# Four attention and scan edits in one kernel: sixteen context buffers, key requests moved, scores by halves, and a skip product on VectorE with its sums on TensorE

## The chip, the core and the metric

The kernel runs on one core of a Trainium2 chip. The metric is the device time of one execution in microseconds (us). The core's engines run side by side and wait for each other by semaphores: TensorE (PE, with its weight loads shown apart as PEld), VectorE (DVE), ScalarE (ACT), GpSimd (POOL) and SyncE (SP), which here does nothing but issue DMA requests, in order.

## The reference, cut to what matters

Two layers run over a sequence of T = 2048 rows of 256 columns. Only two parts are touched by the change.

Attention, 16 heads of width 16:

```python
q, k, v = split_heads(x @ Wq), split_heads(x @ Wk), split_heads(x @ Wv)
ctx = local_attention(q, k, v)              # each block of 128 queries sees 256 keys
idx = [0] + top_k(norm(q), 62) + [T - 1]    # 64 rows of each head
g_ctx = softmax(q[idx] @ k.T / 4) @ v       # those rows see all 2048 keys
ctx = ctx.at[idx].set(g_ctx)
```

A Mamba-2 scan in 16 chunks of 128 rows, 64 heads of width 8, 8 groups:

```python
y = Y_diag + Y_off + D * x        # within a chunk, from the state, and the skip product
out = (y * silu(z)) @ out_proj
```

## The kernel before, in words

The program is a row of blocks, and no engine enters a block before all have left the last: `project` (0 to 87 us of the profiled span), `local_attention` (to 272), `global_attention` (to 333), a mixture of experts, `state_inputs`, `scan` (790 to 1071) and a tail of matrix products. Every order is written out by hand: each engine's instructions stand in the order of its code, and SP's requests in the order of its loop.

`project` works in 16 tiles of 128 rows. SP writes each tile's queries and values to DRAM (L215, L217), and of every second tile the split keys and queries (L223). Between them it issues `first_stacks` (L191): requests that read the first head group back into the stacks `qst` and `kst`, one quarter of the columns at a time (`first_in[q]`), 12 requests to a quarter. Quarters 0 and 1 are read here.

`local_attention` takes 64 steps, 16 blocks for each of four head groups (N = 64). A step's work is spread over the next ones: scores on PE (L767), the largest score on DVE (L648), a correction row through POOL, PE and ACT, transposed scores (L786), exp on ACT, values (L799), a transposition (L813), and on DVE the division into a context buffer `cx` (L637), of which there are CR = 4. SP writes it out (L521), and DVE waits for the write of four steps earlier. SP first issues the values of a head group (L501), quarters 2 and 3 (24 requests), then, step by step, the context writes mixed with the next head group's stacks and values. Beside this DVE runs a search for the 64 rows: 23 steps over the norms, whose finds SP sends through `cand` (L535) at step 14, and 23 steps over `cand` (L674) from step 17. At the end SP waits for the last transposed scores and issues 12 requests for the key stacks of head groups 2 and 3 of the next block, and the block ends when the contexts are written.

`global_attention` has four head groups of two head pairs each. A pair's scores are eight 64x512 products into one 128x2048 bank set `psS` (L961); DVE takes the largest (L913); POOL splits it in two parts (L888, L890); PE turns the parts to rows (L973); ACT copies those below the stacked queries (L936); PE makes the transposed scores by head and half (L985 to L988) for exp on ACT (L944); `values` (L1000) and `turn` (L1008) follow, DVE divides, and POOL scatters the four heads by indirect DMA (L896). POOL's order is: parts of pairs 0 to 3, scatter 0, parts of 4 and 5, scatter 1, and so on.

`scan` takes 16 chunks of 8 steps. A step n: PE makes decay differences two steps ahead (`difference`, L2281), ACT takes exp (L2246), DVE multiplies by the masked products (L2184), PE sums within the chunk into `Yd` (`within`, L2326) in halves, two and three steps later. Once in a chunk come the transpositions (L2263, L2270), the states (L2304, L2158, L2166, L2234), products from the state (`from_state`, L2312, into `Yo`), the next chunk's products (L2293), copied by ACT (L2225) and masked by POOL (L2109). The end of a chunk: DVE writes `gain * Yo` over the chunk's B columns (L2190) and adds `Yd` (`combine`, L2174); POOL has multiplied x by the skip weights (L2118), adds it (L2124) and multiplies by z (L2126).

```python
pool.tensor_tensor(x, x, skip, ALU.mult)                      # L2118, once a chunk
pool.tensor_tensor(y, y, xc[:, 0:XT, cols(c)], ALU.add)       # L2124
pool.tensor_tensor(z[:, :, cols(c)], z[:, :, cols(c)], y, ALU.mult)   # L2126
```

## Time and profile before

| | us |
|---|---|
| median of 3 runs | 1451.25 |
| lowest and highest | 1446.64, 1452.29 |
| the profiled execution, its own time | 1447.58 |
| its span in the trace | 1445.9 |
| PE busy | 1200.4 (83%) |
| DVE busy | 773.8 (54%) |
| ACT busy | 596.5 (41%) |
| POOL busy | 284.4 (20%) |

The busy shares are averages over blocks with different limits, so each block is read by itself: by the timeline of one engine, whose rows give start, duration, engine, line and operation, and in square brackets how long the engine had sat idle before the row and what it had waited for. An xN row merges N instructions that stood together, and its duration runs from the first's start to the last's end.

### The profile page before, as it was taken

The page shows a single profiled execution, that of the slowest core. Times are in us where ns is not written, and L with a number is a line of the kernel's source. Part 1 is how long each engine was busy: PE and PEld are TensorE (multiplying, and loading weights), DVE is VectorE, ACT ScalarE, POOL GpSimd, SP SyncE. Part 2 cuts the span into 40 slices and gives each one's busy share as a digit, 9 for nine tenths or more (in the row PEclk, how much of TensorE's full clock was granted, in tenths as well). Part 3 has the DMA queues.
Part 4 walks back from the last instruction along what each step waited for, and adds up shares of the span by engine and source line. Part 5 has one row for each costly group of instructions (what it writes and reads, how often), then busy time and mean ns, then how long its engine had stood idle before and what let it go on. Part 6 is the DMA issues. An engine that isn't in the chain of part 4 may idle for free. (4 is left out here: it accounts for less than half of the span.)

```text
span 1445.9 us, 23123 instructions
## 1 busy us (share of the span) xinstructions
PE 1200.4 (83%) x8647; PEld 724.8 (50%) x8648; DVE 773.8 (54%) x1423; ACT 596.5 (41%) x984; POOL 284.4 (20%) x403
## 2 busy tenths in 40 slices
PE   6965899572999999468895778777769999999998
PEld 5833566351555666223342444444447455555557
DVE  5764877335331111269698788888866931111114
ACT  2443788343311222164786666666634311111112
POOL 5620273051160000212000233333320000000000
PEclk9976999685899999778997999999989999999999
DMA  4768444307710111320300111111133200000001
GB/s 146 233 183 195 103 106 113 94 5 276 259 59 19 44 44 44 109 87 10 55 0 19 40 36 36 43 36 44 36 87 98 64 0 0 0 1 0 0 0 58
DMA packets 100340, 100.67 MB, mean 70 GB/s; under 512 B 27998, under 2 KB 81790, under 8 KB 100238
## 3 DMA queue, kind: packets, MB, share of 16 engines
q1 hardware_dynamic: 97166, 94.93, 22.9%
q0 software_dynamic: 3072, 4.36, 1.1%
q8 instruction: 67, 1.10, 0.3%
q14 instruction: 35, 0.29, 0.1%
HBM read 69.58 MB, written 29.28 MB: 68 GB/s over the span
## 5 line engine op out<-in xcount | busy, mean ns | idle before, releaser
L2184 DVE SCALAR_TENSOR_TENSOR y<-y,sc_CBm 128x1024 f32<-128x1024 f32 x86 | 125.7, 1478 | 33.6 <-ACT y L2246 33.3
L2705 ACT ACTIVATE tl_gelu<-tl_G 128x512 f32<-128x512 f32 x64 | 38.2, 597 | 248.1 <-PE tl_U L2756 248.1
L2281 PE MATMUL sc_D<-x 128*128 128x512 bf16 x256 | 77.2, 384 | 66.3 <-ACT y L2246 36.2
L2756 PE MATMUL tl_U<-tl_xT,tl_w1T 128*128 128x512 f32 x256 | 120.3, 592 | 0.0
L2756 PE MATMUL tl_G<-tl_xT,tl_w1T 128*128 128x512 f32 x256 | 120.3, 592 | 0.0
L1995 PE MATMUL si_B<-si_xnT,si_wT 128*128 128x512 f32 x256 | 115.4, 611 | 5.0 <-ACT ss_z L1926 4.4
L2558 DVE SCALAR_TENSOR_TENSOR ss_z<-tl_gelu,tl_U 128x512 f32<-128x512 f32 x32 | 22.0, 687 | 136.9 <-ACT tl_gelu L2705 136.9
L2246 ACT ACTIVATE y<-sc_D 128x1024 f32<-128x1024 f32 x86 | 85.3, 1036 | 7.3 <-PE sc_Yd L2326 7.1
L648 DVE TENSOR_REDUCE loc_nmax<-loc_psS 128x2 f32<-128x512 f32 (+1 forms) x128 | 79.6, 663 | 11.3 <-PE loc_psS L767 11.1
L1995 PEld LDWEIGHTS si_B<-si_xnT,si_wT 128*128 128x128 f32 x256 | 49.4, 196 | 71.7 <-issue 60.4
L1510 PE MATMUL ex_bank<-ex_wgu,ex_xnT 128*128 x184 | 82.9, 593 | 0.6 <-ACT ex_xnT L1395 0.6
L2756 PEld LDWEIGHTS tl_U<-tl_xT,tl_w1T 128*128 128x128 f32 x256 | 48.6, 190 | 61.2 <-issue 61.2
L1333 DVE TENSOR_TENSOR ex_xnT<-ex_silus,ex_bank 128x512 f32<-128x512 f32 x23 | 15.8, 688 | 109.4 <-ACT ex_silus L1410 109.4
L2184 DVE SCALAR_TENSOR_TENSOR sc_exm<-sc_exm,sc_CBm 128x1024 f32<-128x1024 f32 x42 | 64.0, 1536 | 13.5 <-ACT sc_exm L2246 13.4
L2756 PEld LDWEIGHTS tl_G<-tl_xT,tl_w1T 128*128 128x128 f32 x256 | 48.3, 190 | 39.4 <-issue 36.7
L740 ACT ACTIVATE loc_probs<-loc_psX 128x1024 f32<-128x1024 f32 x64 | 65.5, 1023 | 4.9 <-PE loc_psX L786 3.5
L732 ACT ACTIVATE qst<-loc_psM 32x512 bf16<-32x512 f32 x64 | 37.7, 589 | 62.6 <-PE loc_psM L776 62.3
L2558 DVE SCALAR_TENSOR_TENSOR tl_hid<-tl_gelu,tl_U 128x512 f32<-128x512 f32 x32 | 21.9, 683 | 72.6 <-ACT tl_gelu L2705 72.6
L2773 PE MATMUL tl_O<-tl_w2T,tl_hid 128*128 128x256 f32 x256 | 60.6, 379 | 0.1
L2281 PEld LDWEIGHTS sc_D<-x 128*128 128x128 bf16 x256 | 17.9, 97 | 83.0 <-issue 78.0
L2326 PE MATMUL sc_Yd<-y,sc_Xm 128*32 128x128 f32 x1376 | 55.8, 282 | 2.7 <-DVE ss_xc L2174 1.5
L2773 PE MATMUL tl_O<-tl_w2T,ss_z 128*128 128x256 f32 x256 | 58.0, 379 | 0.0
(367 smaller groups left out, 2377.6 us busy)
## 6 DMA issues: line engine op xcount, KB each, us to landing
ex_wgu<-in_L_ffn_gate_up_proj SPq DMA_DIRECT2D x8, 1024.0 KB, 14.0
qst<-rest_qk SPq DMA_DIRECT2D x30, 256.0 KB, 4.5
kst<-rest_qk SPq DMA_DIRECT2D x30, 256.0 KB, 4.4
rest_qk<-proj_parts SPq DMA_DIRECT2D x24, 256.0 KB, 3.3
vall<-rest_v SPq DMA_DIRECT2D x4, 1088.0 KB, 8.8
rest_v<-proj_vrow SPq DMA_DIRECT2D x16, 256.0 KB, 2.2
ex_wd<-in_L_ffn_down_proj SPq DMA_DIRECT2D x8, 512.0 KB, 12.3
sc_gain<-rest_rep SPq DMA_DIRECT2D x16, 256.0 KB
```

The costliest lines, as they stand in the source:

```text
L648: dve.tensor_reduce(out=nmax[:, s, 2 * p:2 * p + 2], in_=psS[(2 * n + p) % 3][:, :, lo:hi], axis=AX.X, op=ALU.max, negate=True).then_inc(m ...
L740: act.activation(probs[:, n % 2, :, :, :], psX[:, :, :, :], ACT.Exp, scale=HD ** -0.5).then_inc(exp_done, 1)
L1510: mm = pe.matmul(banks[2 * v + half][:, :], xsT[:, v, c, :], wgu[:, bass.ds(e, 1), c, half * FI:(half + 1) * FI] .rearrange("p e n -> p (e ...
L1995: mm = pe.matmul(B[k % 4][:, :], wT[:, c, w0:w0 + P], xnT[:, c, q * 512:(q + 1) * 512], start=(c == 0), stop=(c == CT - 1))
L2184: dve.scalar_tensor_tensor(out=EX[n % ER], in0=EX[n % ER], scalar=1.0, in1=CBm[:, u, s % 2, s // 2, :].unsqueeze(1).to_broadcast([P, GV, P ...
L2246: act.activation(EX[n % ER].rearrange("p h n -> p (h n)"), D0[n % 2][:, :, :].rearrange("p a n -> p (a n)"), ACT.Exp).then_inc(exp_done, 1)
L2281: mm = pe.matmul(D0[n % 2][:, k, :], dl[:, c % 2, s, :], dm[:, n % DR, 4 * k:4 * k + 4, :], start=True, stop=True)
L2326: mm = pe.matmul(Yd[32 * q:32 * q + 32, m, :], Xm[:, c % 2, w0:w0 + 32], EX[n % ER][:, 4 * (q % 2) + j, :], start=(j == 0), stop=(j == 3), ...
L2558: dve.scalar_tensor_tensor(out=hid[q % 2][:, j, :], in0=gelu[:, n % 2, :], scalar=FP4_SCALE, in1=U[n % 2][:, :], op0=ALU.mult, op1=ALU.mul ...
L2705: act.activation(gelu[:, n % 2, :], G[n % 2][:, :], ACT.Gelu_apprx_tanh).then_inc(gelu_ready, 1)
L2756: mm = pe.matmul(bank[:, :], w1T[:, i, c, j * P:(j + 1) * P], xT[:, q % 2, c, :], start=(c == 0), stop=(c == CT - 1))
L2773: mm = pe.matmul(O[t % 2][:, 0:H], hid[q % 2][:, k, (j // 4) * P:(j // 4 + 1) * P], w2T[:, k, :], start=(k == 0), stop=(k == MT - 1))
```

## The change

1. `local_attention` has CR = 16 context buffers and 16 semaphores for them.
2. The 12 requests for quarter 1 leave `project` and stand in `local_attention` ahead of those for quarters 2 and 3. The 12 requests for the stacks of head groups 2 and 3 leave the end of `local_attention` and open SP's part of `global_attention`.
3. `psS` becomes two halves of 128x1024. DVE reduces each half and takes the smaller of the two negated results; PE fills a half as soon as the last pair's same half has been reduced. `rows` of a group's first pair stands ahead of the last group's `values`, `rows` of its second pair ahead of the next group's scores, and ACT's copies move with them.
4. In the scan DVE makes the skip product (`skipped`, after step 5); PE adds `gain * Yo` and `D * x` into `Yd` by two products with the identity matrix ahead of each first half of `within`; DVE multiplies z by `Yd` (`combine`), and POOL keeps only the masks.

```diff
-                    if QT < t <= 3 * QT:
+                    if QT < t <= 2 * QT:
                         first_stacks((t - 1) // QT - 1, (t - 1) % QT)
...
-        CR = 4
+        CR = 16
...
-                for q in range(NQ // 2, NQ):
+                for q in range(1, NQ):
...
                 sp.wait_ge(x_done, N)
-                for k in range(len(COMBOS)):
-                    load_stack(sp, kst[:, 1, :, :], kq[:, 1, heads_of(2), :, :], 1, T, HALF, g.glo_in[2], [k])
-                for k in range(len(COMBOS)):
-                    load_stack(sp, qst[:, 1, :, :], kq[:, 1, heads_of(3), :, :], 1, T, 0, g.glo_in[3], [k])
...
             def _(sp):
+                kq = g.qk_dram.rearrange("i (m h d) t -> i m h d t", m=2, d=HD)
+                for hg in (2, 3):
+                    load_stack(sp, keys(hg), kq[:, 1, hg * HG:(hg + 1) * HG, :, :], 1, T, 0, g.glo_in[hg])
...
-                    dve.wait_ge(scored, m + 1)
-                    dve.tensor_reduce(out=nmax[:, m:m + 1], in_=psS[:, :], axis=AX.X, op=ALU.max,
-                                      negate=True).then_inc(maxed, 1)
+                    for b in range(HALVES):
+                        dve.wait_ge(scored, HALVES * m + b + 1)
+                        dve.tensor_reduce(out=nhalf[:, m, b:b + 1], in_=psS[b][:, :], axis=AX.X, op=ALU.max,
+                                          negate=True).then_inc(half_maxed, 1)
+                    dve.wait_ge(half_maxed, HALVES * (m + 1))
+                    dve.tensor_tensor(nmax[:, m:m + 1], nhalf[:, m, 0:1], nhalf[:, m, 1:2], ALU.min).then_inc(maxed, 1)
...
+                rows(0, 0)
                 for hg in range(NG):
-                    rows(hg, 0)
                     transposed(hg, 0, 0)
...
+                    rows(hg, 1)
                     if hg + 1 < NG:
                         scores(hg + 1, 0)
-                    rows(hg, 1)
...
                         scores(hg + 1, 1)
+                        rows(hg + 1, 0)
                     values(hg)
...
-                    y = xc[:, XT:2 * XT, cols(c)]
-                    dve.tensor_tensor(y, y, Yd[:, :, :], ALU.add).then_inc(comb, 1)
+                    dve.tensor_tensor(z[:, :, cols(c)], z[:, :, cols(c)], Yd[:, :, :], ALU.mult).then_inc(comb, 1)
+
+                def skipped(c):
+
+                    x = xc[:, 0:XT, cols(c)]
+                    dve.wait_ge(t_done, c + 1)
+                    dve.wait_ge(skip_in, 16 * (c + 1))
+                    dve.tensor_tensor(x, x, skip, ALU.mult).then_inc(dx_ready, 1)
...
+                        if s == 5 and c + 1 < NC:
+                            skipped(c + 1)
...
-                        if c and m == 0:
-                            pe.wait_ge(comb, c)
+                        if m == 0:
+                            if c:
+                                pe.wait_ge(comb, c)
+                            pe.wait_ge(dx_ready, c + 1)
+                            pe.wait_ge(yo_used, c + 1)
+                        for part in (m, XT + m):
+                            pe.matmul(Yd[:, m, :], g.ident[:, :], xc[:, part, cols(c)], start=(part == m), stop=False,
+                                      skip_group_check=True)
...
```

SP's requests around the two places, before (-) and now (+), as a difference; `qst` and `kst` of 16x4x512 are one quarter, of 16x4x2048 a whole head group, `rest_c` is a context write and `glo_gcx` a row of the global block:

```order
 L135 DMA qst<-rest_qk 16x4x512 x6
 L135 DMA kst<-rest_qk 16x4x512 x6
+L135 DMA qst<-rest_qk 16x4x512 x6
+L135 DMA kst<-rest_qk 16x4x512 x6
 L135 DMA qst<-rest_qk 16x4x2048 x6
 L135 DMA kst<-rest_qk 16x4x2048 x6
```

```order
 L135 DMA gst<-rest_gq 16x16x64 x6
 L521 DMA rest_c<-loc_cx 128x64 x12
+L495 UNCONDITIONAL_BRANCH
+L859 UNCONDITIONAL_BRANCH
 L135 DMA kst<-rest_qk 16x4x2048 x6
 L135 DMA qst<-rest_qk 16x4x2048 x6
-L495 UNCONDITIONAL_BRANCH
-L862 UNCONDITIONAL_BRANCH
 L867 DMA rest_c<-glo_gcx 1x64 x8
```

In the first, twelve more requests stand ahead of the first context write. In the second, the branches at L495 and L862 (L859 now) are the change of block: the stack requests stood ahead of it and stand behind it.

PE in the global block, from the last scores of one head group to the first transposed scores of the next, before (`glo_psS` scores, `glo_psO` values, `glo_psM` rows, `glo_psX` transposed scores):

```order
L961 MATMUL glo_psS<-kst,gst 64x512 [waits glo_maxed]
L961 MATMUL glo_psS<-kst,gst 64x512 x7
L1000 MATMUL glo_psO<-glo_probs,vall 32x64 [waits glo_oT_copied,glo_exp_done]
L1000 MATMUL glo_psO<-glo_probs,vall 32x64 x63
L973 MATMUL glo_psM<-identb,glo_mparts 32x128 [waits glo_rows_copied,glo_split]
L985 MATMUL glo_psX<-gst,kst 64x64 [waits glo_exp_done,glo_rows_copied]
```

And now:

```order
L972 MATMUL glo_psS<-kst,gst 64x512 [waits glo_half_maxed]
L972 MATMUL glo_psS<-kst,gst 64x512 x3
L984 MATMUL glo_psM<-identb,glo_mparts 32x128 [waits glo_cx_ready,glo_rows_copied,glo_split]
L1011 MATMUL glo_psO<-glo_probs,vall 32x64 [waits glo_oT_copied,glo_exp_done]
L1011 MATMUL glo_psO<-glo_probs,vall 32x64 x63
L996 MATMUL glo_psX<-gst,kst 64x64 [waits glo_exp_done,glo_rows_copied]
```

The rows product, which waits for POOL's parts (`glo_split`), stood behind the values and stands ahead of them.

PE in the scan, from a chunk's transposition to the first half of the next products, before (`sc_D` differences, `sc_Yd` within, `sc_Yo` from the state):

```order
L2270 MATMUL sc_W<-ident,ss_xc 128x128 x4
L2281 MATMUL sc_D<-x 128x512 x2
L2326 MATMUL sc_Yd<-y,sc_Xm 32x128 x8
L2312 MATMUL sc_Yo<-ss_xc,sc_Sn 128x128 x2
L2281 MATMUL sc_D<-x 128x512 x2
```

And now:

```order
L2268 MATMUL sc_W<-ident,ss_xc 128x128 x4
L2279 MATMUL sc_D<-x 128x512 x2
L2324 MATMUL sc_Yd<-ss_xc,ident 128x128 x2
L2330 MATMUL sc_Yd<-y,sc_Xm 32x128 x8
L2310 MATMUL sc_Yo<-ss_xc,sc_Sn 128x128 x2
L2279 MATMUL sc_D<-x 128x512 x2
```

Two identity products stand ahead of the first half of `within`, in every second step.

## Rows read from the trace of the kernel before

**Rows 1.** SP's timeline to step 14: start us, us, engine, line, request.

```profile
81.99 2.05 SPq L223 DMA_DIRECT2D rest_qk<-proj_parts  x3
...
94.36 3.79 SPq L135 DMA_DIRECT2D kst<-rest_qk  x6
...
131.83 7.49 SPq L521 DMA_DIRECT2D rest_c<-loc_cx  x5
139.36 2.48 SPq L535 DMA_DIRECT2D loc_cand<-loc_vals  x4
```

**Rows 2.** Timeline of POOL, PE and DVE over the same stretch.

```profile
77.67 1.15 POOL L259 TENSOR_TENSOR proj_parts<-proj_rest,proj_parts 128x512 bf16<-128x512 f32 x1 [0.74 <-ACT proj_parts L357]
...
92.52 1.06 PE L767 MATMUL loc_psS<-kst,qst 96*128 96x256 bf16 x4
...
123.57 0.22 DVE L637 TENSOR_TENSOR loc_cx<-loc_psT,loc_rden 128x64 f32<-128x64 f32 x1 [11.50 <-DMA rest_c<-loc_cx]
...
149.71 0.41 DVE L674 MAX8 loc_top<-loc_cand 16x8 f32<-16x256 f32 x1
```

**Rows 3.** DMA view, 94.3:98.2, 139.3:147, 248:263.6: size, us to landing.

```profile
kst<-rest_qk SPq DMA_DIRECT2D x6, 64.0 KB, 2.3
...
loc_cand<-loc_vals SPq DMA_DIRECT2D x4, 4.0 KB, 1.7
...
rest_c<-loc_cx SPq DMA_DIRECT2D x12, 32.0 KB, 1.7
```

**Rows 4.** Stretches: us; busy PE, PEld, DVE, ACT, POOL; clock, DMA, GB/s.

```profile
124.00:143.50 19.50, 16.78 (x142) 10.14 (x146) 13.83 (x36) 8.31 (x14) 2.31 (x12) 0.50 0.70 172
```

**Rows 5.** Timeline of SP and PE, end of `local_attention`.

```profile
263.70 3.75 SPq L135 DMA_DIRECT2D kst<-rest_qk  x6
...
272.18 1.92 PE L961 MATMUL glo_psS<-kst,gst 96*64 96x512 bf16 x8 [9.34 <-PEq L495]
```

**Rows 6.** Timeline of PE and POOL in `global_attention`.

```profile
276.48 1.92 PE L961 MATMUL glo_psS<-kst,gst 96*64 96x512 bf16 x8 [2.38 <-DVE glo_nmax L913]
...
292.13 0.22 PE L985 MATMUL glo_psX<-gst,qst 128*64 128x64 bf16 x1 [0.59 <-ACT gst L936]
...
293.79 1.37 POOL L896 DMA_INDIRECT rest_c<-glo_gcx,places  x1 [2.25 <-DVE glo_gcx L926]
...
298.96 1.99 PE L1000 MATMUL glo_psO<-glo_probs,vall 128*32 128x64 f32 x128
...
300.23 0.21 POOL L890 TENSOR_TENSOR glo_mparts<-glo_nmax,glo_mparts 128x4 bf16<-128x4 f32 x1
...
301.59 0.22 PE L985 MATMUL glo_psX<-gst,kst 128*64 128x64 bf16 x1 [0.58 <-ACT gst L936]
```

**Rows 7.** Groups by line: busy us, mean ns, idle before, its enders.

```profile
L2281 PE MATMUL sc_D<-x 128*128 128x512 bf16 x256 | 77.2, 384 | 66.3 <-ACT y L2246 36.2 <-ACT sc_exm L2246 16.2 <-PEq L1639 13.9
```

**Rows 8.** Timeline of one chunk of the scan, PE, ACT, POOL and DVE.

```profile
908.09 0.71 PE L2312 MATMUL sc_Yo<-ss_xc,sc_Sn 128*128 128x128 f32 x4
908.64 0.59 PE L2281 MATMUL sc_D<-x 128*128 128x512 bf16 x2
...
915.04 1.08 ACT L2225 ACTIVATE sc_CBm<-sc_W 128x512 f32<-128x512 f32 x2 [1.93 <-PE sc_W L2293]
...
916.90 1.27 POOL L2118 TENSOR_TENSOR ss_xc<-ss_xc,sc_skip 128x512 f32<-128x512 f32 x1
917.15 2.11 DVE L2184 SCALAR_TENSOR_TENSOR y<-y,sc_CBm 128x1024 f32<-128x1024 f32 x1 [2.34 <-ACT y L2246]
917.19 0.59 PE L2281 MATMUL sc_D<-x 128*128 128x512 bf16 x2 [1.08 <-ACT y L2246]
...
919.78 1.21 DVE L2184 SCALAR_TENSOR_TENSOR y<-y,sc_CBm 128x1024 f32<-128x1024 f32 x1
...
934.06 0.59 PE L2281 MATMUL sc_D<-x 128*128 128x512 bf16 x2 [1.08 <-ACT sc_exm L2246]
```

**Rows 9.** Timeline of POOL, the last instruction of the scan.

```profile
1069.73 1.26 POOL L2126 TENSOR_TENSOR ss_z<-ss_z,ss_xc 128x512 f32<-128x512 f32 x1
```

More of the change, by code:

```diff
@@ L838, in global_attention @@
         nmax = sb("nmax", [P, NG * PAIRS])
+        nhalf = sb("nhalf", [P, NG * PAIRS, HALVES])
         zero = sb("zero", [P, HG])
@@ L844, in global_attention @@
         gcx = sb("gcx", [SLOTS, NG, HG, HD])
-        psS = pb("psS", [P, T])
+        psS = [pb(f"psS{b}", [P, T // HALVES]) for b in range(HALVES)]
         psX = [pb(f"psX{b}", [P, HS, SLOTS]) for b in range(HALVES)]
@@ L853, in global_attention @@
         swapped = [sem(f"swapped{hg}") for hg in range(NG)]
-        ends_out = sem("ends_out")
+        ends_out, half_maxed = sem("ends_out"), sem("half_maxed")
         def keys(hg):
@@ L931, in _, with rows @@
             def _(act):
+                def rows(m):
+                    act.wait_ge(rows_done, m + 1)
+                    act.activation(gst[PADROW:KALL, 2 * m:2 * m + 2, :],
+                                   psM[PADROW:KALL, 0:P].rearrange("p (h n) -> p h n", n=SLOTS),
+                                   ACT.Copy).then_inc(rows_copied, 1)
+                rows(0)
                 for hg in range(NG):
                     for s in range(PAIRS):
-                        m = hg * PAIRS + s
-                        act.wait_ge(rows_done, m + 1)
-                        act.activation(gst[PADROW:KALL, 2 * m:2 * m + 2, :],
-                                       psM[PADROW:KALL, 0:P].rearrange("p (h n) -> p h n", n=SLOTS),
-                                       ACT.Copy).then_inc(rows_copied, 1)
+                        if s:
+                            rows(hg * PAIRS + s)
                         for h in range(2 * s, 2 * s + 2):
@@ L945, in _ @@
                                                scale=HD ** -0.5).then_inc(exp_done, 1)
+                    if hg + 1 < NG:
+                        rows((hg + 1) * PAIRS)
                     act.wait_ge(pv_done, hg + 1)
@@ L956, in scores @@
                         pe.wait_ge(g.glo_in[hg], 16 * len(COMBOS))
-                    if m:
-                        pe.wait_ge(maxed, m)
-                    for k in range(T // 512):
-                        for h in range(2):
-                            mm = pe.matmul(psS[h * SLOTS:(h + 1) * SLOTS, k * 512:(k + 1) * 512],
-                                           gst[0:KS, 2 * m + h, :], keys(hg)[0:KS, 2 * s + h, k * 512:(k + 1) * 512],
-                                           start=True, stop=True)
-                    mm.then_inc(scored, 1)
+                    for b in range(HALVES):
+                        if m:
+                            pe.wait_ge(half_maxed, HALVES * (m - 1) + b + 1)
+                        for k in range(2):
+                            for h in range(2):
+                                at = b * (T // HALVES) + k * 512
+                                mm = pe.matmul(psS[b][h * SLOTS:(h + 1) * SLOTS, k * 512:(k + 1) * 512],
+                                               gst[0:KS, 2 * m + h, :], keys(hg)[0:KS, 2 * s + h, at:at + 512],
+                                               start=True, stop=True)
+                        mm.then_inc(scored, 1)
                 def rows(hg, s):
@@ L970, in rows @@
                         pe.wait_ge(rows_copied, m)
-                    if s and hg:
-                        pe.wait_ge(cx_ready, hg)
+                    if m > PAIRS:
+                        pe.wait_ge(cx_ready, hg if s else hg - 1)
                     pe.matmul(psM[PADROW:KALL, 0:P], mparts[:, m, :], g.identb[:, :],
@@ L2057, in scan @@
         (own, zeroed, tb_done, t_done, xm_ready, xd_ready, bt_ready, cb_done, cb_copied, cbm_ready, st_done, s_scaled,
-         st_used, sn_ready, yo_done, yo_used, diff_done, exp_done, m_ready, yd_done, comb, dx_ready, summed,
-         out_ready) = [sem(n) for n in (
+         st_used, sn_ready, yo_done, yo_used, diff_done, exp_done, m_ready, yd_done, comb, dx_ready) = [sem(n) for n in (
              "own", "zeroed", "tb_done", "t_done", "xm_ready", "xd_ready", "bt_ready", "cb_done", "cb_copied", "cbm_ready",
              "st_done", "s_scaled", "st_used", "sn_ready", "yo_done", "yo_used", "diff_done", "exp_done", "m_ready",
-             "yd_done", "comb", "dx_ready", "summed", "out_ready")]
+             "yd_done", "comb", "dx_ready")]
         gain_in, skip_in = sem("gain_in"), sem("skip_in")
@@ L2111, in causal @@
                                            channel_multiplier=-1).then_inc(cbm_ready, 1)
-                def skipped(c):
-                    x = xc[:, 0:XT, cols(c)]
-                    pool.wait_ge(t_done, c + 1)
-                    pool.wait_ge(skip_in, 16 * (c + 1))
-                    pool.tensor_tensor(x, x, skip, ALU.mult).then_inc(dx_ready, 1)
-                def gated(c):
-                    y = xc[:, XT:2 * XT, cols(c)]
-                    pool.wait_ge(comb, c + 1)
-                    pool.wait_ge(dx_ready, c + 1)
-                    pool.tensor_tensor(y, y, xc[:, 0:XT, cols(c)], ALU.add).then_inc(summed, 1)
-                    pool.wait_ge(summed, c + 1)
-                    pool.tensor_tensor(z[:, :, cols(c)], z[:, :, cols(c)], y, ALU.mult).then_inc(out_ready, 1)
-                causal(0)
-                skipped(0)
-                for c in range(NC):
-                    if c:
-                        gated(c - 1)
-                    if c + 1 < NC:
-                        causal(c + 1)
-                        skipped(c + 1)
-                gated(NC - 1)
+                for c in range(NC):
+                    causal(c)
             @block.vector
```

4 lines of the change are left out of this document (2 added, 2 removed).

## The prediction, made before the kernel ran

> **What bounds the kernel now.** Read the table of busy shares first: PE works 83% of the span, yet no engine is full in the blocks that the change touches, so each block is read from the row in which an engine sits idle longest, and from what ended it. I read SP's and POOL's timelines where `project` ends, DVE's in the first steps of `local_attention`, PE's at the change to `global_attention` and inside it, and then the groups by line and one chunk of the scan.
>
> End of `project`: POOL has the last split parts ready at 77.67 + 1.15 = 78.82 [rows 2], but SP issues their writes only at 81.99 [rows 1]. It is behind because the requests for quarter 1 stand between the writes. The block ends on SP.
>
> `local_attention`: SP is the late engine again. The 24 stack requests end with `kst` at 94.36 + 3.79 = 98.15 [rows 1]; DVE waits 11.50 us for a context write before it may fill its buffer again [rows 2]; SP has the writes out at 131.83, `cand` at 139.36 [rows 1], and the second search begins at 149.71 [rows 2]. Behind that, DVE has work for every step.
>
> Between the blocks PE stands still for 9.34 us [rows 5], most of it while SP issues twelve requests. In `global_attention` PE waits for the largest score, 2.38, and for ACT's rows, 0.59 [rows 6]; one head group takes 301.59 − 292.13 = 9.46 us.
>
> In the scan a chunk takes 934.06 − 917.19 = 16.87 us [rows 8]. The differences wait 36.2 + 16.2 = 52.4 us for ACT's exp [rows 7], 3.5 a chunk over 15 chunks. ACT waits in turn for buffers that DVE's multiplies free: these take 1.21 us, but 2.11 where POOL's `tensor_tensor` runs beside them [rows 8]. So it is a ring PE, ACT, DVE, with POOL slowing one link.
>
> **The change part by part**, against the profiled execution's own 1447.58 us (1.7 outside its span of 1445.9); the median of the runs is 3.7 above it.
>
> A. End of `project`. Twelve requests go; a `kst` six takes 3.79 [rows 1], so 0.63 each, 7.6 us in all, and SP's lag of 81.99 − 78.9 = 3.1 is smaller than that. The last writes go when POOL is done: **−3.1**. Nothing less, unless SP lags for another reason (0 is that end).
>
> B. First half of `local_attention`. The twelve requests now stand first in its queue, so everything behind them on SP is 7.6 later: `rest_c` of step 14 at 131.83 − 3.1 + 7.6 = 136.3 (SP's queue there is issue alone if no write is waited for). Five context writes at 0.6 and four `cand` at 2.48 in all [rows 1] make 141.8, and landing at 1.7 [rows 3] 143.5, with the gaps that sixteen buffers close about 143.1. The search began at 149.71, so −6.6, of which A is 3.1: **−3.5**. What goes is the 11.50 wait; what comes is a new one: the fourth block's scores, at 92.52 now [rows 2], need quarter 1, and this lands where quarter 2 did, 94.36 + 3.79 + 2.3 [rows 1, 3] = 100.45, less 3.1 = 97.3. PE wants it 3.1 before 92.52, at 89.4, so it stands some 8 us, with ACT and DVE behind it, but these 8 fit under the 11.50 that is gone. PE may come out of the new wait at its lower level, as it stood at a granted clock of 0.50 behind the old one, with 16.78 of 19.5 us busy [rows 4]: **+1.5**, between 0 (it is so today) and +4 (a quarter of those 16.78).
>
> C. Change of block. Twelve requests after 263.70, two times 3.75 [rows 5], keep the block open to 271.2. Without them it ends when the last context write has landed, 1.7 [rows 3] after 263.70, 265.4: **−5.9**. In the next block they stand first, 7.5 us long, and the head groups that need them come more than 15 us later.
>
> D. `global_attention`. The first head group gains about 2: half of the 2.38 wait, since scores refill one half while DVE reduces the other, and the 0.59 before 292.13 [rows 6]. But the rows of the next head group now stand ahead of the last one's values and need POOL's parts, which POOL makes only behind the scatter that starts at 293.79, ready at 300.23 + 0.21 = 300.44 [rows 6]. From 292.13 that is 8.3; rows (about 0.3) and values (1.99) follow, with a handover 10.7, against 9.46. PE has run out of other work 1.9 earlier. So +1.25 in each of two groups, +2.5; one more for a lower clock behind these waits (estimate; the bounds are 0 and +3): **+1.5**, between −3 (ACT and PE find the parts in time) and +5.
>
> E. Scan, 14 full periods. Off: POOL's three `tensor_tensor` a chunk, and with them the long multiplies, 0.90 each, two a chunk. On: a skip product on DVE, a 128x512 operation, half of a 1.21 multiply, about 0.65, where DVE idles 2.34 in one wait alone [rows 8]. On: eight identity products on PE, four pairs. A pair is the same four records as the two products from the state, whose next instruction starts 908.64 − 908.09 = 0.55 later, at most the 0.71 that they last [rows 8]; 2.2 us a chunk. No view of before shows one into an open `Yd`, so 0.55 is the nearest row; the ends are half of it and 0.71.
>
> The last link of a period is fixed: the next products end at 915.04, ACT copies them, takes exp, and PE starts at 917.19, 2.15 later [rows 8]. Before it lie 16.87 − 2.15 = 14.72, with 3.5 − 1.08 = 2.4 of waits. The waits go, three of the four pairs come, the fourth standing behind the products (1.65): 13.97 + 2.15 = 16.1. PE's work without a wait is 16.87 − 3.5 + 2.2 = 15.6. I take 15.87, between the two because the partial waits at 1.08 shrink but do not vanish: −1.0 a chunk, **−14**. Ends: with 0.71 a pair 14.72 − 2.4 + 2.13 + 2.15 = 16.6, −4; with half of 0.55 PE is at 14.5 and the chain at 15.3, −22.
>
> The Trainium skill ("FP8 and Floating Point Precision", section "TensorE Precision Notes") says that true FP32 takes four passes through the array. By it a 128-column product is, as an estimate, 512 columns at 2.4 GHz, 0.21 us, and the eight 1.7 a chunk in place of 2.2; the sum would be some 7 lower. The row has weight loads in it and decides.
>
> F. End of the scan. POOL's last multiply starts at 1069.73 and takes 1.26 [rows 9], behind an addition of 1.27 of the same kind [rows 8]; with the two handovers 2.7. Now DVE's combine is last. Two long multiplies of 0.90 in the last chunk go too: **−4.5** (−2.5 if they were covered).
>
> Sum: −3.1 − 3.5 + 1.5 − 5.9 + 1.5 − 14 − 4.5 = −28.0, so 1419.6, **1420 us**.
>
> **The rivals.**
>
> 1. *The identity products cost what they save.* Pairs of 0.71 and waits half left: E is −4 to 0, so 1430 to 1434. For it: PE has the least room in a chunk, 13.4 of 16.87 without a wait. Against: 3.5 us of waits have room for 2.2.
>
> 2. *SP falls further behind in `local_attention`.* The eight-microsecond stall carries through to the end: 10 us more, 1430. For it: SP's queue ends the blocks at both places. Against: SP has no wait in [rows 1] between requests that the stall would lengthen, since writes come later than blocks.
>
> 3. *DVE's multiplies stay long.* POOL was not what stretched them; then the ring keeps its 16.87, and the skip product adds 0.65 × 14 = +9: E turns from −14 to +9 and F to −2.5, so 1420 + 25 = 1445, no change. Against: in [rows 8] the 2.11 stands beside POOL's 1.27 at 916.90, and the next, with POOL idle, is 1.21. The Trainium skill ("Perfetto Trace Analysis", section "Optimizing Scalar/DVE Operations") notes that GpSimd and DVE share a read port, so that moving work between these two might not help. The rows agree on the sharing, but not on the conclusion, as most of the moved work goes to PE.
>
> 4. *Slower.* PE's waits do not shrink when work is put between them: exp sets the pace, each difference is issued only when exp has freed its bank, and the pairs stand ahead of `within`, whose end frees DVE's buffers. Then all 2.2 add to the 16.87, 14 × 2.2 = +31 in place of −14, and the rest keeps its −14: 1465. It decides from the point where the scan loses more than the 14 that the other terms give, 1.0 a chunk: when the waits take up less than 1.2 of the 2.2. Against: waits ended by ACT's exp are for ACT to be done, and ACT does nothing more than before.
>
> **How the numbers follow.** Forecast 0.75, rival 1 0.11, rival 2 0.05, rival 3 0.05, rival 4 0.04. A measurement can tell about 0.5%, 7 us, from no change. The forecast and rivals 1 and 2 are faster, 0.91 together; rival 3 is no change; rival 4 slower. The range: low with E at −22, D at −3 and a B of nothing added for the clock, 1420 − 8 − 4.5 − 1.5 = 1406; high with rival 1's 1434 and the upper end of D, +3.5, 1438.
>
> **What the changed profile would show.** A: SP's last `rest_qk` writes at about 79. B: a wait of about 8 us on PE at the fourth scores, ended by a `kst` DMA; no wait of DVE for `rest_c`; the search's second part at 143 less the shift at most. C: PE's wait at the block change 3 to 4 us, not 9.34. D: PE waiting 1.9 us for POOL ahead of the rows of the third and fourth head group. E: period 15.9, every multiply about 1.22, PE's waits for ACT under 1 us a chunk, pairs 0.55 apart. F: the scan's last instruction on DVE. I am wrong if the period is 16.6 or more with the pairs at 0.71 (rival 1), if multiplies of 2.1 stay though POOL has only its masks (rival 3), or if the waits on exp stand as they are beside the new pairs (rival 4); and in B if the search begins later than 147.

## The result, and the profile after

The changed kernel takes 1414.15 us (median of 4 runs, 1412.82 to 1415.02), against 1450.2 for the kernel before beside it: a ratio of 0.9753, 95% interval 0.9731 to 0.9775. Forecast were 1420 and a range of 1406 to 1438. The profiled execution took 1413.97 us, its span is 1412.2; against the 1447.58 of before it is 33.6 shorter, and the forecast sum was 28.0.

The first row of each block says where the time came from. From the trace before, PE's first local scores, POOL's first row behind the global block, PE's first difference of the scan and PE's first product behind it (timelines, columns as in [rows 1]):

```profile
88.08 1.76 PE L767 MATMUL loc_psS<-kst,qst 96*128 96x192 bf16 x8 [11.09 <-POOLq L583]
...
333.29 0.31 POOL L1123 MEMSET ex_zero<- 128x256 f32 x1 [4.48 <-POOLq L2833]
...
790.44 1.86 PE L2281 MATMUL sc_D<-x 128*128 128x512 bf16 x4 [13.90 <-PEq L1639]
...
1075.14 20.08 PE L2731 MATMUL tl_O<-tl_wT,ss_z 128*128 128x256 f32 x83 [7.65 <-DMA tl_wT<-in_L_attn_out_proj_w]
```

The same places in the trace after, and between them those that answer to [rows 1, 2, 5]: SP's last split parts, PE's new wait, `cand`, the second search, SP's last context writes and PE's first global scores:

```profile
79.10 1.58 SPq L223 DMA_DIRECT2D rest_qk<-proj_parts  x3
...
84.70 1.76 PE L763 MATMUL loc_psS<-kst,qst 96*128 96x192 bf16 x8 [7.45 <-POOLq L579]
...
96.00 1.04 PE L763 MATMUL loc_psS<-kst,qst 96*128 96x256 bf16 x4 [6.68 <-DMA kst<-rest_qk]
...
139.57 2.49 SPq L535 DMA_DIRECT2D loc_cand<-loc_vals  x4
...
143.18 0.42 DVE L670 MAX8 loc_top<-loc_cand 16x8 f32<-16x256 f32 x1 [8.53 <-DMA loc_cand<-loc_vals]
...
241.87 14.47 SPq L521 DMA_DIRECT2D rest_c<-loc_cx  x12
...
258.13 1.92 PE L972 MATMUL glo_psS<-kst,gst 96*64 96x512 bf16 x8 [2.62 <-PEq L495]
...
319.29 0.31 POOL L1135 MEMSET ex_zero<- 128x256 f32 x1 [4.56 <-POOLq L2837]
...
777.74 1.48 PE L2279 MATMUL sc_D<-x 128*128 128x512 bf16 x3 [14.28 <-PEq L1651]
...
1041.31 23.02 PE L2735 MATMUL tl_O<-tl_wT,ss_z 128*128 128x256 f32 x96 [4.96 <-DMA tl_wT<-in_L_attn_out_proj_w]
```

Differences of these starts:

| block | change, us | forecast |
|---|---|---|
| `project` | -3.4 | A -3.1 |
| `local_attention` and the block change | -10.7 | B, C -3.5 + 1.5 - 5.9 = -7.9 |
| `global_attention` | 0.0 | D +1.5 |
| blocks that were not touched, to the scan | +1.3 | 0 |
| `scan` | -21.1 | E, F -14 - 4.5 = -18.5 |
| behind the scan | +0.1 | 0 |

Three kinds of waits answer to steps B and D. PE waits 6.68 us at the fourth scores, where some 8 were forecast. DVE waits 8.53 for `cand`; the prediction did not name this wait but forecast its end, the search at 143.1, and it begins at 143.18. In the global block PE waits twice for POOL's parts, 1.68 and 1.75 where 1.9 was forecast:

```profile
275.09 0.22 PE L996 MATMUL glo_psX<-gst,qst 128*64 128x64 bf16 x1
...
283.44 0.23 PE L984 MATMUL glo_psM<-identb,glo_mparts 128*32 128x128 bf16 x1 [1.68 <-POOL glo_mparts L890]
283.54 1.99 PE L1011 MATMUL glo_psO<-glo_probs,vall 128*32 128x64 f32 x128
285.46 0.22 PE L996 MATMUL glo_psX<-gst,kst 128*64 128x64 bf16 x1
...
293.70 0.23 PE L984 MATMUL glo_psM<-identb,glo_mparts 128*32 128x128 bf16 x1 [1.75 <-POOL glo_mparts L890]
293.80 3.02 PE L1011 MATMUL glo_psO<-glo_probs,vall 128*32 128x64 f32 x128
```

A head group takes 285.46 - 275.09 = 10.37 us, in place of 9.46 [rows 6]. The next one takes 11.3: behind its wait PE was granted a clock of 0.64 (293.70 to 296.80 us), and the values last 3.02 in place of 1.99.

In the scan every multiply is short now (view of one line: count, least, median and greatest ns, first and last start; the other 42 lie between 1215 and 1226):

```profile
L2180 DVE SCALAR_TENSOR_TENSOR y<-y,sc_CBm x86: 1214/1219/1226, 787.9 to 1033.4; 128x1024 f32<-128x1024 f32 x86
```

In one chunk (the rows answer to [rows 8]) the pair of identity products stands 885.00 - 884.46 = 0.54 ahead of the next row, and a chunk takes 898.04 - 882.31 = 15.73:

```profile
882.31 0.59 PE L2279 MATMUL sc_D<-x 128*128 128x512 bf16 x2 [0.64 <-ACT y L2244]
...
884.46 0.61 PE L2324 MATMUL sc_Yd<-ss_xc,ident 128*128 128x128 f32 x4
885.00 0.38 PEld L2330 LDWEIGHTS sc_Yd<-sc_exm,sc_Xm 128*32 128x32 f32 x16
...
888.10 0.59 PE L2279 MATMUL sc_D<-x 128*128 128x512 bf16 x2 [0.27 <-ACT y L2244]
...
889.06 0.65 PE L2330 MATMUL sc_Yd<-y,sc_Xm 128*32 128x128 f32 x16
...
898.04 0.59 PE L2279 MATMUL sc_D<-x 128*128 128x512 bf16 x2 [0.64 <-ACT y L2244]
```

From a difference to the products behind it PE takes 889.06 - 888.10 = 0.96 with a pair between them, and 0.52 in a step without one (882.31 to 882.83). So a pair adds 0.44 to a step, 1.8 a chunk where 2.2 was forecast. PE's waits ahead of the differences, 66.3 us before [rows 7], are 36.5 now:

```profile
L2279 PE MATMUL sc_D<-x 128*128 128x512 bf16 x208 | 66.4, 383 | 36.5 <-PEq L1651 14.3 <-ACT y L2244 11.8 <-issue 5.1
```

ACT's exp ends 16.3 of them (11.8, and 4.5 for the other tile), 1.1 a chunk in place of 3.5.

A longer measure is the view of one line: the next chunk's products, their count, ns, and the first and last start. Before, then after:

```profile
L2293 PE MATMUL sc_W<-ss_xc x256: 272/272/577, 795.3 to 1049.7; 64*128 64x128 f32 x128
```

```profile
L2291 PE MATMUL sc_W<-ss_xc x256: 272/272/577, 782.2 to 1021.4; 64*128 64x128 f32 x128
```

Over 15 chunks these are 254.4 and 239.2 us, 16.96 and 15.95 a chunk: -15.2. (The first interval is longer and the last chunk's second half is counted, so one chunk by its rows takes less, 16.87 and 15.73; a difference of two kernels is the same by either measure within about 0.1 a chunk.) From the last products to the tail it is 25.4 and 19.9: -5.5. The rest, -0.4, is at the scan's start. DVE's combine is last now, at 1036.49, where POOL ended at 1069.73 + 1.26 [rows 9].

### The profile page after: what moved, and what is told of

Its sections match the earlier page's. It is cut to its first block and busy times, and to the rows that moved or that the text cites. A ratio compares the mean times of both kernels' runs of the same rounds, so it can differ in the third digit from the quotient of the medians.

```text
span 1412.2 us, 23565 instructions
## 1 busy us (share of the span) xinstructions
PE 1215.2 (86%) x8855; PEld 760.7 (54%) x8904; DVE 751.0 (53%) x1455; ACT 598.8 (42%) x984; POOL 209.9 (15%) x355
## 5 line engine op out<-in xcount | busy, mean ns | idle before, releaser
L2180 DVE SCALAR_TENSOR_TENSOR y<-y,sc_CBm 128x1024 f32<-128x1024 f32 x86 | 104.0, 1220 | 32.1 <-ACT y L2244 32.1
L2279 PE MATMUL sc_D<-x 128*128 128x512 bf16 x208 | 66.4, 383 | 36.5 <-PEq L1651 14.3
L1345 DVE TENSOR_TENSOR ex_xnT<-ex_silus,ex_bank 128x512 f32<-128x512 f32 x23 | 15.8, 687 | 109.4 <-ACT ex_silus L1422 109.4
L2180 DVE SCALAR_TENSOR_TENSOR sc_exm<-sc_exm,sc_CBm 128x1024 f32<-128x1024 f32 x42 | 50.8, 1220 | 14.4 <-ACT sc_exm L2244 14.4
L2777 PEld LDWEIGHTS tl_O<-tl_w2T,tl_hid 128*128 128x128 f32 x256 | 48.3, 190 | 18.8 <-issue 12.9
```

The source lines that it names most:

```text
L2180: dve.scalar_tensor_tensor(out=EX[n % ER], in0=EX[n % ER], scalar=1.0, in1=CBm[:, u, s % 2, s // 2, :].unsqueeze(1).to_broadcast([P, GV, P ...
L2279: mm = pe.matmul(D0[n % 2][:, k, :], dl[:, c % 2, s, :], dm[:, n % DR, 4 * k:4 * k + 4, :], start=True, stop=True)
L2777: mm = pe.matmul(O[t % 2][:, 0:H], hid[q % 2][:, k, (j // 4) * P:(j // 4 + 1) * P], w2T[:, k, :], start=(k == 0), stop=(k == MT - 1))
```

## The experiments

Each is one edit on the changed kernel, but for the last four runs, which join edits; each has 4 or 5 runs, with the kernel before beside it (medians 1447.80 to 1449.64). The times below are medians, against the changed kernel's 1414.15. Below 0.5%, 7 us, the medians of two kernels tell little, so each is read from the blocks of its profiled execution. Blocks that no edit touches differ too: from the global block to the scan it is 457.11 to 458.45 us in the changed kernel and the runs below, and from the second search to the block change 114.80 to 116.92 in all but the one that moves requests there.

**Quarter 1 back in `project`.**

```diff
-                    if QT < t <= 2 * QT:
+                    if QT < t <= 3 * QT:
-                for q in range(1, NQ):
+                for q in range(2, NQ):
```

> The changed kernel with the twelve requests for quarter 1 back in project. Theory (SP's queue alone sets both the end of project and the start of the second search): project ends 3.4 us later, so the first scores start at 88.1 in place of 84.7; SP enters local_attention with twelve requests (7.6 us) less ahead of it, so cand is issued 7.6 - 3.4 = 4.2 us earlier, at 135.4, and the second search begins at 139.0 in place of 143.2. PE's wait of 6.68 us for the key stack goes, and the block change comes some 4 us earlier: 1410 us, 4 faster than the changed kernel (median 1414). Then the move of quarter 1 was itself a loss, hidden behind the gain of the sixteen buffers. Rival (the gain at the end of project is kept through local_attention, something other than SP's count of requests starts the search): the search begins 3.4 later, at 146.6, and the kernel takes 1417.

1409.61 us. PE's first scores and the second search:

```profile
89.02 1.76 PE L763 MATMUL loc_psS<-kst,qst 96*128 96x192 bf16 x8 [12.23 <-POOLq L579]
...
140.72 0.41 DVE L670 MAX8 loc_top<-loc_cand 16x8 f32<-16x256 f32 x1 [6.96 <-DMA loc_cand<-loc_vals]
```

`project` ends 4.3 later and the search begins 2.5 earlier; PE's wait for the key stack is gone. The theory holds, with 2.5 in place of 4.2: the move of quarter 1 by itself is a loss, because SP's queue, in which the requests then stand, is what the search waits for. The loss is 2.3 at the block change (255.80 in place of 258.13); the other 2.2 of the profiled execution lie in the global block and behind it, which this edit does not touch.

**Four buffers.** `CR = 4` in place of 16.

> The changed kernel with 4 context buffers in place of 16, all else kept. Theory (SP is bound by the count of its requests; the buffers take away only the time in which it waits for contexts that DVE has not made, because DVE waits for writes): DVE waits again, 5 us or more, at its fifth context, but cand is issued only 0 to 4.2 us later than the 139.6 of the changed kernel (4.2 is what the kernel before lost there: 131.83 to 139.36 after a queue that by its requests alone would have come to 135.2). Search at 143.2 to 147.4, time up by 3, 1417. Rival (the wait of 11.50 us in the kernel before was time of its own, and the buffers gave all of it): the search at 154, time 1425.

1424.86 us: the rival, to the microsecond, and my theory fell. DVE's fifth context, SP's `cand` and the search:

```profile
127.75 0.23 DVE L633 TENSOR_TENSOR loc_cx<-loc_psT,loc_rden 128x64 f32<-128x64 f32 x1 [12.65 <-DMA rest_c<-loc_cx]
...
143.60 2.48 SPq L535 DMA_DIRECT2D loc_cand<-loc_vals  x4
...
154.00 0.41 DVE L670 MAX8 loc_top<-loc_cand 16x8 f32<-16x256 f32 x1
```

SP issues `cand` where the theory had it, 4.0 later, but the search waits for nothing at 154.00: DVE itself is late, by its 12.65 and the slow stretch behind. There it waits 4.3 more for context writes, and PE, which had done nothing from 120 to 128, has a granted clock of 0.54, near the lower of its two levels (0.50). The way to the search with sixteen buffers ran at 1.00 (stretch views, four buffers, then sixteen; columns as in [rows 4]):

```profile
128.00:150.00 22.00, 19.14 (x180) 11.86 (x180) 15.30 (x40) 10.15 (x17) 2.45 (x12) 0.54 0.63 158
```

```profile
100.00:135.00 35.00, 28.88 (x419) 18.43 (x419) 32.48 (x84) 24.52 (x41) 5.51 (x27) 1.00 0.84 202
```

With sixteen, DVE was at the search at 143.18 - 8.53 = 134.65, 19.35 earlier than at 154.00, and waited 8.53 of that for `cand`. So the sixteen buffers gave 10.8 us at the search; they turned a block in which DVE was late into one in which SP is.

**`cand` ahead of the third context write.**

```diff
                 for i in range(STEPS):
+                    if i == 8:
+                        sp.wait_ge(first_step, 23)
+                        for q in range(NQ):
+                            sp.dma_start(cand[...], vals[...]).then_inc(cand_in, 16)
...
-                        sp.wait_ge(first_step, 23)
-                        for q in range(NQ):
-                            sp.dma_start(cand[...], vals[...]).then_inc(cand_in, 16)
```

> The changed kernel with SP's four cand requests moved ahead of the third context write, as sixteen buffers let the context writes wait. The changed kernel has DVE idle 8.53 us before the second search, for cand. Theory (only SP's place for cand holds the search back): cand is issued at about 127.5 to 130, the search begins when DVE gets there, at 134 to 136, the whole program moves 7 to 8.5 us earlier: 1406. Rival (the DMA queues are full there, with a DMA share over 1 from 115 to 135 us, and cand lands late behind a megabyte of values): search at 138 or later, gain 5 or less. Second rival (something else sets the end of local_attention): the wait goes and the block change stays where it is, 1414.

1406.59 us. The four runs lie between 1403.73 and 1410.12, and the profiled one is the slowest of them; in it the block change is at 254.32, 3.8 earlier:

```profile
129.03 5.56 SPq L520 DMA_DIRECT2D loc_cand<-loc_vals  x4
...
137.40 0.42 DVE L671 MAX8 loc_top<-loc_cand 16x8 f32<-16x256 f32 x1 [1.71 <-DMA loc_cand<-loc_vals]
```

SP's place for `cand` was what held the search, which begins 5.8 earlier. The first rival is right in part: the four requests took 5.56 us to issue in place of 2.49, and the wait did not go wholly. Of the 5.8, 2.0 are lost again up to the block change, as much as that stretch differs from run to run.

**Rows behind the values.**

```diff
                         scores(hg + 1, 1)
-                        rows(hg + 1, 0)
                     values(hg)
+                    if hg + 1 < NG:
+                        rows(hg + 1, 0)
```

ACT's copy moves with it.

> The changed kernel with the rows of the next head group's first pair again behind the last head group's values, on PE and on ACT; the halves stay. Theory (the price in step D of the prediction): PE's two waits for POOL's parts, 1.68 and 1.75 us, go under the values, ACT's wait of 0.6 for the copied row comes back, and the two head groups take 9.5 each in place of 10.4 and 11.3: the global block is 2 to 3 us shorter, 1411.5. Rival (POOL's scatter sets the pace of the groups whatever PE's order): the block keeps its length within 0.5 us.

1411.11 us; the global block, from PE's first scores to POOL's first row behind it, is 317.04 - 259.01 = 58.03 in place of 61.16. Rows and transposed scores of a head group, behind its values:

```profile
284.91 0.22 PE L984 MATMUL glo_psM<-identb,glo_mparts 128*32 128x128 bf16 x1
285.71 0.22 PE L996 MATMUL glo_psX<-gst,kst 128*64 128x64 bf16 x1 [0.58 <-ACT gst L937]
```

The waits for POOL are gone and ACT's 0.58 is back: the order of the rows cost 3.1, as much as the halves gave together with the other moves of rows, which no run takes apart. Other runs bear the price out and show what it is made of. In the five with the rows behind (this one and the last four) the block takes 57.88 to 58.40. In the seven with the rows ahead and the stack requests moved it takes 59.27 to 60.78 where PE came out of both waits at its full clock, about 61.1 where the values behind one of them lasted 3 us in place of 2, and 61.92 to 62.18 where both did.

**Stack requests back at the end of `local_attention`**, as in the lines that the change removed.

> The changed kernel with the twelve requests for the stacks of head groups 2 and 3 back at the end of local_attention. Theory (step C): the block change waits for SP's queue again, PE's idle time there goes from 2.62 to 9.3 us, and nothing of it is given back in global_attention, where the requests now stand beside work: 6 to 7 us more, 1421. Rival (in the global block the same requests press on the first head group's work, so their absence there pays back): 3 or less, 1417 or below.

1421.93 us. PE's first global scores:

```profile
265.75 1.92 PE L973 MATMUL glo_psS<-kst,gst 96*64 96x512 bf16 x8 [9.59 <-PEq L495]
```

The wait is 7.0 longer and the kernel 7.8 slower. Nothing shows that any of it is given back: the global block is 62.26 long, at the upper end of what the kernels with the requests moved take. The theory holds.

**Scan without identity products.**

```diff
-                        for part in (m, XT + m):
-                            pe.matmul(Yd[:, m, :], g.ident[:, :], xc[:, part, cols(c)], ...)
...
-                                           ..., start=False, stop=(j == 3),
+                                           ..., start=(j == 0), stop=(j == 3),
```

> The changed kernel without the eight identity products of each chunk of the scan; the gain and skip products are left out of the sums, so the scan's y lacks them. What the pairs cost on the path. Theory (step E: PE sets the period now, the pairs took the place of its waits and a little more): the period falls from 15.95 us (products to products, 239.2 us over 15 chunks) by 1.0 to 1.6, not by the whole 2.2, as waits for ACT's exp come back: 14.6, time 1394. Rival (the pairs lie in waits that are there anyway): the period stays within 0.3, time 1411 or more. Second rival (PE is full): 2.2 a chunk, 13.8, time 1381.

1402.22 us; the products, and the group of the differences with its idle time:

```profile
L2291 PE MATMUL sc_W<-ss_xc x256: 272/272/580, 781.5 to 1009.9; 64*128 64x128 f32 x128
```

```profile
L2279 PE MATMUL sc_D<-x 128*128 128x512 bf16 x208 | 67.0, 386 | 49.6 <-ACT y L2244 20.3 <-PEq L1651 14.3 <-ACT sc_exm L2244 9.0
```

The period is 228.4 / 15 = 15.23. The pairs cost 0.72 a chunk of the 1.8 that they add to PE's steps, less than the theory's 1.0 and more than the rival's 0.3; 0.87 a chunk lies in waits that are back when they go (36.5 to 49.6 us over 15 chunks), and 0.2 is not found.

**POOL kept busy**, by three additions a chunk on the x columns of a chunk that is done.

```diff
+                def beside(c):
+                    x = xc[:, 0:XT, cols(c)]
+                    pool.tensor_tensor(x, x, x, ALU.add).then_inc(extra, 1)
...
                 for c in range(NC):
+                    if c:
+                        pool.wait_ge(comb, c)
+                        beside(c - 1)
+                        beside(c - 1)
+                    if c + 1 < NC:
+                        causal(c + 1)
+                        if c:
+                            beside(c - 1)
```

> The changed kernel with three idle additions of 128x512 a chunk on POOL, where the kernel before had its three: one behind the masks, two behind DVE's combine. They work in the x columns of a chunk that is done, and nobody waits for them. Theory (step E: POOL's work beside them is what made two of DVE's multiplies a chunk 2.1 in place of 1.2 us): two multiplies a chunk of 2.1 are back, and since exp waits for DVE's buffers and PE for exp, the period grows by 0.5 to 1.2, time 1422 to 1432. Rival A (POOL did not stretch them): multiplies stay at 1.22, time 1414. Rival B (they are stretched, but DVE's 2.4 us of waiting a chunk hides it): multiplies of 2.1 and a period within 0.2 of 15.95, time 1414 to 1417.

1431.24 us; two multiplies with POOL's rows beside them, and the products:

```profile
887.93 1.04 POOL L2131 TENSOR_TENSOR ss_xc<-ss_xc 128x512 f32<-128x512 f32 x1
888.17 1.87 DVE L2198 SCALAR_TENSOR_TENSOR y<-y,sc_CBm 128x1024 f32<-128x1024 f32 x1 [2.18 <-ACT y L2262]
...
894.38 3.02 POOL L2131 TENSOR_TENSOR ss_xc<-ss_xc 128x512 f32<-128x512 f32 x2 [5.42 <-DVE ss_z L2180]
894.54 1.96 DVE L2198 SCALAR_TENSOR_TENSOR y<-y,sc_CBm 128x1024 f32<-128x1024 f32 x1 [0.24 <-ACT y L2262]
```

```profile
L2309 PE MATMUL sc_W<-ss_xc x256: 272/272/577, 783.7 to 1037.4; 64*128 64x128 f32 x128
```

253.7 / 15 = 16.91: nobody waits for POOL here, and its work alone costs 0.96 a chunk. The theory holds, with multiplies of 1.87 and 1.96 where 2.1 was expected; 0.96 is nearly all of the 1.01 by which the period had become shorter.

**The skip product alone back on POOL**, behind its masks.

```diff
-                        if s == 5 and c + 1 < NC:
-                            skipped(c + 1)          # DVE
...
                 for c in range(NC):
                     causal(c)
+                    skipped(c)                      # POOL
```

> The changed kernel with the skip product alone back on POOL, behind the masks of its chunk; the sums stay identity products on PE, the last multiply by z stays on DVE. Theory (POOL stretches the one multiply beside it by 0.9, and DVE has 0.68 less to do): the first multiply of a chunk takes 2.1, the period moves by 0 to 0.4, time 1414 to 1420: a product of this size costs the same on either engine. Rival (every POOL operation beside DVE is a loss of its 0.9 on the path): period 16.9, time 1428.

1428.44 us, and a period of (1034.1 - 782.5) / 15 = 16.77 by the same view:

```profile
L2289 PE MATMUL sc_W<-ss_xc x256: 272/272/578, 782.5 to 1034.1; 64*128 64x128 f32 x128
```

```profile
886.67 1.27 POOL L2129 TENSOR_TENSOR ss_xc<-ss_xc,sc_skip 128x512 f32<-128x512 f32 x1
886.91 2.11 DVE L2180 SCALAR_TENSOR_TENSOR y<-y,sc_CBm 128x1024 f32<-128x1024 f32 x1 [3.05 <-ACT y L2242]
```

My theory fell, the rival holds: one stretched multiply, 0.89 longer, costs 0.82 a chunk (0.90 by the rows of one chunk: the next such multiply begins at 903.54, 16.63 later, in place of 15.73), though DVE has one operation less and idles 3.05 us just before. It is the first multiply of the chunk, and the chain runs through it. The Trainium skill ("Perfetto Trace Analysis", section "Optimizing Scalar/DVE Operations") notes that GpSimd and DVE share a read port. These rows agree, 2.11 against 1.22 with POOL idle; they show the stretching, not the port. Here it is a reason to take work off POOL.

**Three edits together** (quarter 1 back, `cand` ahead, rows behind), and then the values of head groups 1 to 3 requested three steps later (`9 <= i < 12`).

> Three edits of the runs before together on the changed kernel: quarter 1 back in project, cand ahead of the third context write, the next head group's rows behind the values. By their blocks they gave 2.3 us (block change at 255.8 in place of 258.1), 3.8 (254.3) and 3.1 (global block 58.0 in place of 61.2). Theory (first two share one wait, DVE's for cand, 6.96 with the first edit alone): the search begins at 135 to 137, cand still landing behind the megabytes of values; block change at 252 to 253, total -5.5 - 3.1 = 1405. Rival (with the wait for cand gone from SP's queue, the twelve requests in project cost their 4.3 us at its end again and give nothing): block change at 256 or later, 1409.

> As the run with all three edits, and the three requests for the values of head groups 1 to 3 (1.1 MB each) three steps later, behind cand. Theory (cand's requests took 5.56 us in place of 2.49 and landed late because the queues were full with those values, at 290 GB/s): SP issues cand in 2.5 us as soon as the first search has ended, near 126, it lands by 131, DVE does not wait, and the search begins when DVE is there, at 133.8 to 134.5: 1 to 2.5 us earlier than with the three edits alone, 1403. Rival (values of head group 1 come too late for step 19): PE waits for them, block change no earlier.

1402.84 and 1401.37 us; ratios 0.9685 (0.9667 to 0.9702) and 0.9674 (0.9655 to 0.9693) to the kernel before. Both beat the changed kernel, whose interval starts at 0.9731; between them the runs tell no difference. `cand` and the search, of the first and of the second:

```profile
123.64 6.64 SPq L520 DMA_DIRECT2D loc_cand<-loc_vals  x4
...
132.88 0.42 DVE L671 MAX8 loc_top<-loc_cand 16x8 f32<-16x256 f32 x1
```

```profile
124.27 2.49 SPq L520 DMA_DIRECT2D loc_cand<-loc_vals  x4
...
133.38 0.41 DVE L671 MAX8 loc_top<-loc_cand 16x8 f32<-16x256 f32 x1
```

With the three, DVE waits for `cand` no more, the search begins at 132.88 where 135 to 137 was expected, and the block change is at 249.52, earlier than the expected 252; the rival falls. The later values bring SP's issue from 6.64 back to 2.49, as expected, but the search does not begin earlier: `cand` was no longer what it waited for.

**Pairs ahead of differences**, on the last kernel: the fourth pair of a chunk ahead of the first difference of the next, then three of the four pairs ahead of the difference that comes next. In both a pair's first product opens its columns of `Yd` between the two halves of another sum, and the sums no longer hold what they held; why is not shown. They are read for their time alone.

```diff
                     for s in range(SG):
+                        if s == 0 and c:
+                            added(c - 1, 3)      # the two identity products
                         if n + 2 < NG8:
                             difference(n + 2)
```

> On the last run's kernel (three edits, and the values later): in the scan the fourth pair of identity products of a chunk is issued ahead of the first difference of the next chunk, where PE waits 0.64 us for ACT's exp, in place of two steps' work later. Leaving all pairs out gave 0.72 us a chunk of their 2.2, so 1.5 lie in waits. Theory (the wait at the chunk's edge is free for a pair, 0.55 us): the period falls by 0.3 to 0.5, time 1394 to 1397. Rival (the period is set by the chain through ACT and DVE, and PE only waits at another place): within 0.1, 1401.

> As the run before, with three of the four pairs issued ahead of the difference that PE reaches first (the fourth, which waits for DVE's products of the chunk's start, stays). Theory: at the other two places PE waits little for exp, 0.3 and less, so a pair of 0.55 there delays the difference, and with it exp, as much as it saves behind: like the run before within 3 us. Rival (every pair ahead of a difference delays the ring by 0.55): slower than the run before by 0.5 to 1.1 a chunk, 8 to 16 us.

1400.11 and 1409.08 us. The products of the two:

```profile
L2293 PE MATMUL sc_W<-ss_xc x256: 272/272/579, 769.0 to 1008.2; 64*128 64x128 f32 x128
```

```profile
L2293 PE MATMUL sc_W<-ss_xc x256: 272/272/577, 767.9 to 1015.2; 64*128 64x128 f32 x128
```

The periods are 239.2 / 15 = 15.95, as on the kernel under it (239.2), and (1015.2 - 767.9) / 15 = 16.49. A pair in PE's wait at the chunk's edge gives nothing: the wait there is gone, and the one three differences later grows from 0.27 to 0.72. Two more ahead of differences cost 0.54. Both rivals hold. As far as these runs show, PE's own work does not set the period; the chain through ACT and DVE does, and PE counts where it delays a difference.

## Why the prediction was right, and where its steps were off

The time, 1414, lies 6 below the forecast and inside the range. Every block moved the way that was forecast but the global one, which was to be 1.5 longer and kept its length, and no rival came true. Of the signs, two were off: PE waits 2.62 at the block change, not 3 to 4, and 1.1 a chunk for ACT, not under 1.

A. Right in size, 3.4 for 3.1. But it is no gain of its own: with the requests back in `project`, the search is 2.5 earlier. The prediction had their price, 7.6, in step B, and did not draw the conclusion.

B. The path was right, 143.18 for 143.1 (the sign "143 less the shift at most" takes A off twice). The mis-sized term is the +1.5 for PE's clock. Behind the new wait PE was at its lower level only until 100, then at 1.00. It fell again behind DVE's wait for `cand`:

```profile
143.00:162.00 19.00, 14.21 (x168) 8.89 (x170) 18.13 (x60) 9.50 (x16) 2.45 (x12) 0.78 0.57 141
```

But there DVE had 18.13 of 19 us to do, and no loss shows: from the search to the block change the time went from 122.5 to 114.9, 7.5 less, where C's 5.9 less 1.5, 4.4, had been forecast, and in the runs without that wait it is no shorter (116.6 and 115.6). The prediction calls SP the late engine of this block; the rows before and the four-buffer run show that DVE was late at the search, and not SP: `cand`, issued by 141.84, had landed well before 149.71 [rows 1 to 3].

C. -5.9 forecast (its own figures, 271.2 and 265.4, give -5.8); PE's wait fell from 9.34 to 2.62, -6.7. The path was right. The forecast let the last write land 1.7 behind the end of its issue and kept some 0.9 for the change of block; PE starts 258.13 - (241.87 + 14.47) = 1.79 behind the end of that issue, for both.

D. Both mechanisms right: the waits for POOL, and their price (2.5 and one more forecast for rows and clock, 3.1 measured by the rows put back). The one for the clock stood on no row; here it was 3.02 - 1.99 = 1.03, in one of the two groups, and in other runs it came in none or in both. The first head group's term was mis-sized: the block came out at 0.0 in place of +1.5, so without the rows' order it gains 3.1, not 2.

E. -14 forecast, -15.2 measured; the closeness is in part luck. The waits fell by the 2.4 a chunk of the working, from 3.5 to 1.1. The mis-sized term is the pair, 0.44 where 0.55 stood: with three pairs of 0.44 the working gives 15.8 in place of 16.1, and one chunk takes 15.73. The 15.87 that was taken came near this as a value between 16.1 and PE's 15.6, not from a chain; and 15.6 is not the floor that PE's work sets, as the fourth pair moved into a wait changed nothing. The runs show what the parts are worth. Without pairs the period is 15.23, 1.73 less than 16.96; the pairs give back 0.72; POOL kept busy gives back 0.96, and beside it the pairs hardly show (16.91, and 16.96 before without them). Rival 1's pair of 0.71 and rival 3's long multiplies did not appear; rival 4's condition, that waits do not take up work, fell with most of the pairs' time taken up.

F. -4.5 forecast, -5.5 measured. POOL's chain behind the combine was 2.67 (from 1068.32, the combine's end, to 1070.99), as priced. The rest, 2.8, is more than the two stretched multiplies of 0.90 that were counted. Before, three of the last chunk's were long; here two of them, of which one alone takes 1.22:

```profile
1058.75 4.49 DVE L2184 SCALAR_TENSOR_TENSOR sc_exm<-sc_exm,sc_CBm 128x1024 f32<-128x1024 f32 x2
```

## What to carry to other kernels

Price a moved request by the queue that it joins, not only by the one that it leaves: the twelve requests freed 3.4 us where they had stood, and in all they lost 2.3 by the next block change. When a wait goes, ask which engine the next meeting point waits for: sixteen buffers made DVE 19.35 us earlier at the search, and the place of four small requests in SP's queue held 8.53 of it back. An engine that nobody waits for still costs time where it slows another on the path.

## What the runs showed that was not expected

One POOL operation of 1.27 us, beside the first multiply of a chunk, cost 0.82 us in every chunk, though DVE waited 3.05 us just before that multiply. And SP's time to issue the same four requests went from 2.49 to 6.64 us when 1.1 MB requests stood in the queues ahead of them.
